# Spectral convolution: weight tiles of four frequencies, planes by pairs, one result buffer stored through GpSimd

### What is the reference?

```python
def _gn(v, G=32, eps=1e-5):
    g = v.reshape(B_, G, C_ // G, H_, W_)
    m = jnp.mean(g, axis=(2, 3, 4), keepdims=True)
    s = jnp.var(g, axis=(2, 3, 4), keepdims=True)
    return ((g - m) / jnp.sqrt(s + eps)).reshape(v.shape)
...
x_freq = jnp.fft.rfft2(x, norm='ortho')
x_seg = x_freq[:, :, :n_heads * mpx, :].reshape(Bn, C, n_heads, mpx, freq_W)
w = weights_real.astype(jnp.complex64) + 1j * weights_imag.astype(jnp.complex64)
out_top = jnp.einsum('bihxy,hioxy->bohxy', x_seg, w)
out_top = out_top.reshape(Bn, cout, n_heads * mpx, freq_W)
out_freq = jnp.pad(out_top, ((0, 0), (0, 0), (0, freq_H - n_heads * mpx), (0, 0)))
x_out = jnp.fft.irfft2(out_freq, s=(Hn, Wn), norm='ortho')
return x_out + bias
...
x = x + _L0_conv_ref(_gn(x), ...)
```

### What was edited?

A weight slot now holds the weights of four kx rows and all channels, so each row of a transfer is 4 x 65 fp32 numbers, 1,040 bytes in place of 520; there are half as many weight transfers of twice the size. Planes come two kx rows at a time, into two slots. The turned plane has one slot, built in five pieces of 13 ky. There is one result buffer in place of two, and GpSimd's queue stores it in one transfer; the layout of `g_spectrum` is changed to match. The first weights are loaded in four pieces as the input ring comes free, and ScalarE's queue takes half of the first planes. The input of the inverse stage is loaded one turn earlier, and its first spectrum rows except the last two kx before the last store has landed.

```diff
+    WK = 4
...
+    W_PIECES = 4
...
-        g_dram = nc.dram_tensor("g_spectrum", (KX, 2, CO, B * KY), fp32, kind="Internal").ap()
+        g_dram = nc.dram_tensor("g_spectrum", (KX, CO, 2, B * KY), fp32, kind="Internal").ap()
...
-        wring = ctx.enter_context(nc.sbuf_tensor("wring", [P, 2 * CO * 2 * KY], fp32))
-        arena = ctx.enter_context(nc.sbuf_tensor("arena", [P, 3 * KY * KG * B + 2 * 2 * B * KY], fp32))
+        wring = ctx.enter_context(nc.sbuf_tensor("wring", [P, 2 * CO * WK * KY], fp32))
+        arena = ctx.enter_context(nc.sbuf_tensor("arena", [P, 4 * 2 * KY * B], fp32))
...
+        planes = arena[:, 0:3 * PLANE // 2].rearrange("p (s k g y b) -> p s k g y b", s=3, k=2, g=BG, y=KY)
+        first_planes = arena[:, 0:PLANE].rearrange("p (k g m) -> p k g m", k=KG, g=BG)
+        g_st = arena[:, 3 * PLANE // 2:2 * PLANE].rearrange("p (n y) -> p n y", y=KY)
+        g3 = wring[:, WT:2 * WT].rearrange("p (s o b y) -> p s o b y", s=2, o=OQ, b=B)
+        v16 = arena[:, 0:2 * CH * H].bitcast(fp16).rearrange("p (s v b h m) -> p s v b h m", s=2, v=2, b=CB, h=H0)
...
-            def load_w(t_head, x0, slot, parts=2):
-                for r, w in enumerate((w_real, w_imag)[:parts]):
-                    src = w.rearrange("h i o x y -> h i o (x y)")[bass.ds(t_head, 1), :, :, bass.ds(x0 * KY, 2 * KY)]
-                    sp.dma_start(w_sb[C * r:C * r + C, slot], src.rearrange("h i o m -> (h i) o m"))\
-                        .then_inc(w_loaded[slot], 16)
+            def load_w(t_head, x0, slot, o=slice(0, CO)):
+                src = w_real.rearrange("h i o x y -> h i o (x y)")[bass.ds(t_head, 1), :, o, bass.ds(x0 * KY, WK * KY)]
+                sp.dma_start(w_sb[0:C, slot, o], src.rearrange("h i o m -> (h i) o m")).then_inc(w_loaded[slot], 16)
...
-            def load_planes(q, h):
-                src = f_dram[bass.ds(q, 1), :, :, h * KG:h * KG + KG].rearrange("q r c k g m -> (q r c) (k g m)")
-                sp.dma_start(planes[:, h].rearrange("p k g y b -> p (k g y b)"), src).then_inc(pl_loaded[h], 16)
+            def load_planes(q, m):
+                src = f_dram[bass.ds(q, 1), :, :, 2 * m:2 * m + 2].rearrange("q r c k g m -> (q r c) (k g m)")
+                sp.dma_start(planes[:, m % 2].rearrange("p k g y b -> p (k g y b)"), src).then_inc(pl_loaded[m % 2], 16)
...
-            def store_g(i, m):
-                copied = (i * BODY2 + m + 1) * G_ACT
-                sp.wait_ge(g_dve, copied)
-                sp.wait_ge(g_act, copied)
-                if isinstance(i, int) and i == 0 and m == 0:
-                    sp.wait_ge(bias_added, 1)
-                for k in range(2):
-                    dst = g_dram[bass.ds((i * BODY2 + m) * 2 + k, 1)].rearrange("k r o m -> (k o) r m")
-                    src = g_st[CO * k:CO * k + CO, m % 2].rearrange("p (r b) y -> p r (b y)", r=2)
-                    sp.dma_start(dst, src).then_inc(g_stored[m % 2], 16)
+                src = f_dram[0, 0, c, 0:KG, g].rearrange("c k g m -> c k (g m)")
+                sp.dma_start(first_planes[c, :, g].rearrange("p k g m -> p k (g m)"), src).then_inc(pl_loaded[0], 16)
+            def load_g3(i, s, k=slice(0, KX)):
+                for o in range(OQ):
+                    for r in range(2):
+                        src = g_dram[k, bass.ds(i * OQ + o, 1), r].rearrange("k o m -> k (o m)")
+                        dst = g3[2 * k.start + r:2 * k.stop:2, s, o].rearrange("p b y -> p (b y)")
+                        sp.dma_start(dst, src).then_inc(g3_loaded[s], 16)
             end = NH - 1
-            for j in range(BODY1 - 4):
+            for j in range(BODY1 - XR):
                 refill(end, j)
-            load_w(0, 0, 0)
             for n in range(2):
                 sp.wait_ge(f_stored[n], 32 * (UNITS // BI - BG) // 2)
             load_first(slice(0, FIRST_C), slice(0, BG))
-            for j in range(BODY1 - 4, BODY1):
+            for j in range(BODY1 - XR, BODY1):
                 refill(end, j)
-            load_w(0, 2, 1)
+                if j % 2:
+                    n = (j - (BODY1 - XR)) // 2
+                    load_w(0, 0, 0, slice(n * CO // W_PIECES, (n + 1) * CO // W_PIECES))
             sp.wait_ge(f_stored[0], 32 * UNITS // BI // 2)
             sp.wait_ge(f_stored[1], 32 * (UNITS // BI // 2 - 1))
...
-            load_planes(0, 1)
+            load_w(0, WK, 1)
...
+                if not (last and m > 1):
                     sp.wait_ge(mix_done, (i * BODY2 + m + 1) * GPQ)
-                if not (last and m >= BODY2 - 2):
-                    load_w(head, x0, m % 2, parts=1)
-                elif m == BODY2 - 2:
-                    load_x3(0, 0)
-                    load_x3(0, 1, 0, UB // 2)
+                    load_planes(*((i, m + 2) if m < 2 else (i + 1, m - 2)))
                 if m % 2 and not last:
-                    load_planes(i + 1, m // 2)
-                store_g(i, m)
+                    load_w(head, x0 + m // 2 * WK, m // 2)
+                elif m == 1:
+                    for j in range(XS3):
+                        load_x3(0, j)
...
+            sp.wait_ge(mix_done, NQ * GPQ)
+            load_g3(0, 0, slice(0, KX - 2))
+            sp.wait_ge(g_stored, 16 * NQ)
+            load_g3(0, 0, slice(KX - 2, KX))
...
+            def store_g(i, m):
+                copied = (i * BODY2 + m + 1) * G_ACT
+                pool.wait_ge(g_dve, copied)
+                pool.wait_ge(g_act, copied)
+                if isinstance(i, int) and i == 0 and m == 0:
+                    pool.wait_ge(bias_added, 1)
+                dst = g_dram[bass.ds((i * BODY2 + m) * 2, 2)].rearrange("k o r m -> (k o) (r m)")
+                pool.dma_start(dst, g_st[:, :, :].rearrange("p n y -> p (n y)")).then_inc(g_stored, 16)
+            for m in range(BODY2):
+                store_g(0, m)
+            with pool.Fori(1, ITER2) as i:
+                for m in range(BODY2):
+                    store_g(i, m)
...
-                piece = w_sb[:, m % 2, n * CO // WP:(n + 1) * CO // WP]
+                eighth = m % 2 * WP + n
+                piece = w_sb[:, m // 2, eighth * CO // 8:(eighth + 1) * CO // 8]
...
+            def build(i, m, n):
+                if n == 0:
+                    wait_planes(i, m)
+                wait(dve, mix_done, (i * BODY2 + m - 1) * GPQ + n + 1 if not (isinstance(i, int) and i + m == 0) else 0)
+                y = slice(n * GK, n * GK + GK)
+                nc.vector.tensor_scalar(planes[0:C, 2, :, :, y].rearrange("p k g y b -> p (k g) (y b)"),
+                                        planes[C:P, m % 2, :, :, y].rearrange("p k g y b -> p (k g) (y b)"),
+                                        -1.0, None, ALU.mult).then_inc(pl_dve, 1)
...
-                wait(dve, g_stored[m % 2], i * 64 + (m // 2) * 32)
+                wait(dve, g_stored, (i * BODY2 + m) * 16)
                 dve.wait_ge(mix_done, (i * BODY2 + m) * GPQ + 1)
-                dst = g_st[:, m % 2, :, 0:GK].rearrange("p n y -> p y n")
...
+                for n in range(GPQ):
+                    if not (last and m == BODY2 - 1):
+                        build(*((i, m + 1) if m + 1 < BODY2 else (i + 1, 0)), n)
+                    if n < WP and not (first and m == 0):
+                        weight_max(i, m, n)
...
+            def load_imag(head, x0, slot, o=slice(0, CO)):
+                src = w_imag.rearrange("h i o x y -> h i o (x y)")[bass.ds(head, 1), :, o, bass.ds(x0 * KY, WK * KY)]
+                act.dma_start(w_sb[C:P, slot, o], src.rearrange("h i o m -> (h i) o m")).then_inc(w_loaded[slot], 16)
+            def load_first(c, g):
+                src = f_dram[0, 1, c, 0:KG, g].rearrange("c k g m -> c k (g m)")
+                dst = first_planes[C + c.start:C + c.stop, :, g].rearrange("p k g m -> p k (g m)")
+                act.dma_start(dst, src).then_inc(pl_loaded[0], 16)
+            def imag_piece(j):
+                act.wait_ge(t_done, ((NH - 1) * BODY1 + j + 1) * QUADS)
+                act.wait_ge(bn_done, ((NH - 1) * BODY1 + j + 1) * QUADS)
+                n = (j - (BODY1 - XR)) // 2
+                load_imag(0, 0, 0, slice(n * CO // W_PIECES, (n + 1) * CO // W_PIECES))
+            def border(j):
+                if j == BODY1 - XR:
+                    for n in range(2):
+                        act.wait_ge(f_stored[n], 32 * (UNITS // BI - BG) // 2)
+                    load_first(slice(0, FIRST_C), slice(0, BG))
+                elif j > BODY1 - XR and j % 2 == 0:
+                    imag_piece(j - 1)
+            steps_of(act, step, border)
+            imag_piece(BODY1 - 1)
+            act.wait_ge(f_stored[0], 32 * UNITS // BI // 2)
+            act.wait_ge(f_stored[1], 32 * (UNITS // BI // 2 - 1))
+            load_first(slice(FIRST_C, C), slice(0, BG - 1))
+            act.wait_ge(f_first, 16)
+            load_first(slice(FIRST_C, C), slice(BG - 1, BG))
+            act.wait_ge(f_stored[1], 32 * (UNITS // BI // 2 - 1) + 16)
+            load_imag(0, WK, 1)
...
```

(183 more changed lines are left out.)

### Where does the old version spend its time?

How to read it: one execution, slowest core, us unless ns; L and a number is a source line. 1 busy time by engine, 2 the same in 40 slices (tenths; PEclk the granted TensorE clock), 3 DMA queues, 4 the chain that set the end, 5 groups by cost and what they waited for, 6 DMA issues and landing times.

```text
span 2931.3 us, 73915 instructions
## 1 busy us (share of the span) xinstructions
PE 2416.1 (82%) x31616; PEld 2333.1 (80%) x31616; DVE 1599.6 (55%) x2262; ACT 1095.4 (37%) x1122; POOL 305.0 (10%) x1241
## 2 busy tenths in 40 slices
PE   7999999999999917556557556658998898998989
PEld 7999999999999917556457456648997798887978
DVE  5555555555555314544544544446775676766757
ACT  2444444444444404333333333322332232322323
POOL 2323332323332200000000000000000000000000
PEclk9999999999999958777768777769999999999999
DMA  6666776666776799999999999998999999999998
GB/s 198 196 190 195 227 215 199 192 192 194 226 217 196 168 211 266 301 294 329 297 291 317 308 297 312 302 281 315 382 373 341 341 367 352 370 338 340 374 345 304
DMA packets 519827, 817.18 MB, mean 279 GB/s; under 512 B 9184, under 2 KB 271328, under 8 KB 501088
## 3 DMA queue, kind: packets, MB, share of 16 engines
q1 hardware_dynamic: 396128, 748.20, 80.6%
q10 hardware_dynamic: 123360, 63.90, 9.2%
HBM read 541.53 MB, written 270.53 MB: 277 GB/s over the span
## 4 chain that ended last, share of the span: by engine, by line
PE 66%; DMA 15%; SPq 10%; DVE 5%; issue 3%; ACT 0%; POOL 0%; DVEq 0%; ACTq 0%; POOLq 0%
PE ps L947 17%; PE ps L854 16%; PE ps L867 16%; PE ps L959 13%; DMA g_spectrum<-arena 12%; SPq L314 7%; DVE small L595 5%; PE ps L922 3%; DMA wring<-L_conv_weights_imag_dram 1%; PE ps L881 1%; SPq L288 1%; PE ps L883 1%; SPq L332 1%; PE ps L882 1%; DMA f_spectrum<-arena 0%
## 5 line engine op out<-in xcount | busy, mean ns | idle before, releaser
L922 PE MATMUL ps<-arena,wring 128*64 128x64 f32 x8320 | 527.5, 302 | 399.2 <-DVE small L595 208.6
L922 PEld LDWEIGHTS ps<-arena,wring 128*64 128x64 f32 x8320 | 519.9, 221 | 406.8 <-issue 390.5
L947 PE MATMUL ps<-tab,arena 128*64 128x128 f32 x8192 | 520.2, 280 | 88.1 <-issue 59.2
L947 PEld LDWEIGHTS ps<-tab,arena 128*64 128x64 f32 x8192 | 455.3, 140 | 117.7 <-issue 91.7
L833 ACT ACTIVATE arena<-ps,small 128x1024 f16<-128x1024 f32 x256 | 285.0, 1113 | 679.7 <-PE ps L947 679.7
L854 PE MATMUL ps<-tab,wring 128*128 128x128 f32 x4096 | 537.8, 277 | 1.5 <-issue 1.5
L752 ACT ACTIVATE arena<-ps,stat 128x390 f32<-128x390 f32 (+1 forms) x384 | 342.1, 891 | 492.9 <-PE ps L867 492.8
L867 PE MATMUL ps<-tab,arena 128*128 128x130 f32 x4096 | 522.0, 275 | 0.0
L696 DVE SCALAR_TENSOR_TENSOR arena<-ps,small,arena 128x1024 f16<-128x1024 f32 x256 | 328.7, 1284 | 336.8 <-ACT arena L833 336.8
L854 PEld LDWEIGHTS ps<-tab,wring 128*128 128x128 f32 x4096 | 495.2, 193 | 1.7 <-issue 1.7
L867 PEld LDWEIGHTS ps<-tab,arena 128*128 128x128 f32 x4096 | 489.7, 191 | 0.1
(11 more groups left out here) (34 smaller groups left out, 397.5 us busy)
## 6 DMA issues: line engine op xcount, KB each, us to landing
wring<-in_x_dram SPq DMA_DIRECT2D x128, 1024.0 KB, 14.7
out_dram<-wring SPq DMA_DIRECT2D x63, 2048.0 KB, 15.7
wring<-L_conv_weights_real_dram SPq DMA_DIRECT2D x32, 2080.0 KB, 23.8
g_spectrum<-arena SPq DMA_DIRECT2D x64, 1040.0 KB, 20.7
arena<-g_spectrum SPq DMA_DIRECT2D x64, 1040.0 KB, 16.1
f_spectrum<-arena SPq DMA_DIRECT2D x30, 2080.0 KB, 12.8
arena<-f_spectrum SPq DMA_DIRECT2D x15, 4160.0 KB, 34.8
wring<-L_conv_weights_imag_dram ACTq DMA_DIRECT2D x30, 2080.0 KB, 26.2
```

The source lines that it names most:

```text
L922: ins = nc.tensor.matmul(ps_g[(m * GPQ + n) % 4][C * k:C * k + C, y], w_sb[:, m % 2, :, k * KY + n * GK + y], planes[:, s::2 - s, 2 * (m % ...
L947: ins = nc.tensor.matmul(ps_v[n % 2][KH * r:KH * r + KH, b, :, o], g3[:, s, o, n * CB + b, r:r + KH], table.rearrange("p (h m) -> p h m", ...
```

### How fast was the old version?

| what | value |
|---|---|
| median of 3 runs | 2934.17 us |
| profiled execution: time, span | 2933.31 us, 2931.3 us |
| PE busy, share of the span | 2416.1 us, 82% |
| VectorE, ScalarE, GpSimd busy | 1599.6, 1095.4, 305.0 us |
| 1150 to 1900 us (mixing): PE busy, granted clock, DMA rate | 445.27 us, 0.75, 306 GB/s |
| 2150 to 2931 us (inverse): PE busy, granted clock, DMA rate | 716.30 us, 0.95, 349 GB/s |

### What happened to the run time?

The kernel after the change takes 3167.97 us (median of four runs, 3164.12 to 3170.02) against 2932.84 us before: a ratio of 1.08, with a 95% interval of 1.0782 to 1.0819. It is slower by 235 us.

The account below looks back on a forecast made before the run. The prediction took the mixing stage, about 900 us, to be bound by the DMA engines. From 2934 us it took 105 for wider rows, added 30 for friction and took 23 at the borders: about 2836 us, range 2770 to 2930.

Parts of the forecast that it names:

- A turn closes in about 25 us, and friction eats 30 us.: Mixing stage, single result buffer: a turn closes in about 25 us, close to the DMA bound; 30 us allowed for friction.
- 14 us foretold: Mixing stage: a 2 MB store, 22.9 us in the chain before, was given 14 us in its own queue.
- the sum: Mixing turn: ScalarE's four copies of 1.69 us and three fifths of a 3.67 us build, 9 us, plus issue and store.
- The wider weight rows save about 105 us.: Mixing stage: 1040 B packets take about 13 ns from 131,072 packets over 16 engines, near 105 us.
- the 57 estimated: Weight loads in mixing: estimated 57 ns per 1040 B packet, between bounds of 48 ns and 70 ns (no gain).
- the prediction's working: Mixing stage: time saved per packet, times 131,072 packets over 16 engines, taken as all in the bound stage.
- A slower result would come from a store that keeps its 22.9 us beside two loading queues, a turn of 34 us.: Mixing stage, strongest way to slower: 32 turns add about 190 us, time near 3070 us; slower given 0.16.
- The start of mixing gains 15 us, since the last unit's store no longer waits behind weights.: Border into mixing: the last unit's store waited 26 us behind weights; weights in pieces start earlier, worth perhaps 15 us.
- The inverse stage begins some 8 us sooner after mixing.: Border from mixing to inverse stage: the inverse begins some 8 us earlier.
- the sign that had been foretold: Whole kernel: faster, given 0.80, from 2934 to about 2836 us.

### Why was the prediction wrong?

The main cause of the slowdown is the order of VectorE's work behind the single result buffer. VectorE's copy of the first of a turn's five groups must wait for the previous store, and the four weight maxima stood behind that copy, with PE's last group waiting for them. Store 14 us, copy 1.7, maxima and pieces of the turned plane 11.7, PE's last group 3.4, ScalarE's last copy 1.7 and about 1 us of hand-over follow one another in each turn: some 33 us (mixing took 1052 us for 32 turns) in place of 27 (863 us). With the four maxima put ahead of the copy, and nothing else changed, the kernel took 2941.6 us in place of 3168.0.

- *A turn closes in about 25 us, and friction eats 30 us.* This is the step that failed. The store was sized rightly: 14 us foretold, 13.9 us measured. For the time between the landing of a store and the next store the sum held only ScalarE's copies and its share of the turned plane, 9 us. It left out the way through VectorE and PE: the four maxima of 2.3 us, which were on the chain that ended last before the change too, but only once in two turns, and PE's last group, which waits for them. From landing to next store were 19 us, not 9. With the maxima ahead of the copy the turns that go from store to store took 22.5 to 28.8 us, so the rest of the sum was near. Other turns then waited for planes, with the DMA engines full (a share of 1.00); the mean of 26.4 us (845 us for 32 turns) is thus not the loop's alone, and its nearness to 25 is partly chance.
- *The wider weight rows save about 105 us.* The direction was right, the size too high. At first the saving was hidden behind the longer turn. With both faults mended (the maxima ahead of the copy, and the first spectrum load split into 48 and 16 rows) a packet of 1,036 bytes took 59.1 ns, near the 57 estimated, and going back to rows of 520 bytes, two transfers for each weight tile, cost 55 us (2882.6 to 2937.2). Part of that, how much is open, is ScalarE's wait for the issue of the second transfer on its own queue, 155.7 us in 600. What was too large is the step from packets to time of the stage. A narrow packet took 37.9 ns there, two of them 16.7 ns more than a wide one; by the prediction's working, on 131,072 wide packets over 16 engines, that would be 137 us. But with the narrow rows the times of all packets added up to 1.08 of the time of 16 engines. They overlap, so time taken off a packet need not come off the stage in full.
- *A slower result would come from a store that keeps its 22.9 us beside two loading queues, a turn of 34 us.* The length of the turn was nearly met, by another cause, which is luck: the store was quick and the DMA engines had time to spare, at 254 GB/s. The time of near 3070 us does not follow from its own terms: 2934 and 190, less the 23 at the borders, are 3101.
- *The start of mixing gains 15 us, since the last unit's store no longer waits behind weights.* Right, and more than foretold: that store started at 1040.4 us in place of 1065.6, and the first mixing matmul came 26 us earlier. No run takes the parts of this change apart.
- *The inverse stage begins some 8 us sooner after mixing.* This failed too: the gap between them grew by 67 us. The first load of the spectrum was split into 62 and 2 rows, and the 62 came at 53 GB/s while all compute engines stood still. With 48 and 16 rows alone the kernel took 3094.1 us, 74 us less.

With both mended the change gave 2882.6 us (2854.9 to 2888.0), about 50 us less than before it: the sign that had been foretold, and half the size. That a second result buffer would have cured the order as well is only argued, from the kernel before, whose copy waited for the store of two turns earlier; beside the wider tiles it wasn't tried.

### What carries over to other kernels?

When two buffers become one, write down everything that lies between the release of the buffer and its next use on every engine, not on the busiest alone; work that needs no buffer but stands behind its wait in one engine's program is now in the loop, and moving it ahead of the wait took it out of the loop here. When a transfer is split to start a part of it early, split it into row counts that all engines can share, such as the 48 and 16 here, and look at the DMA share of the window, not only at the start time. A shorter cost per byte showed here only once the loop of waits was shorter than the transfers. And a saving per packet is not yet a saving of the stage where packets of several queues overlap.

### What did the hardware show that was not expected?

Loads of 62 rows of 8,320 bytes moved 53 GB/s with a DMA share of 0.13, which is two engines of sixteen; the queue needed 9.7 us for each transfer of 504 KB, and a split into 48 and 16 rows took the whole gap from 96 to 25 us. The Trainium skill, "DMA: Bandwidth & Descriptors", in its section "Why a DMA increments its semaphore by 16 and not by 1", says that a transfer is dealt to the largest number of engines, up to 16, that divides the length of the slowest dimension on both sides. For 62 that is two, and the trace agrees: 0.13 of 16 engines are 2.1, and from 2142 to 2178 us two packets are under way 98% of the time.

A 2 MB store issued by GpSimd occupied that engine for 0.53 us and landed in 13.9 us (median) with two other queues at work, and it landed in 11.9 us when the DMA engines were at 321 GB/s.

The time of a packet is not fixed: 1,036 bytes took 50.7 ns in the kernel whose DMA engines were 0.73 busy, and 59.1 ns in the one where they were 0.99 busy. Added up, the packets' times can exceed the time of 16 engines (1.09 in the mixing stage before the change), so packets overlap, and a nanosecond saved on each packet need not be saved in the stage.

A queue can hold the engine that issues on it: with two transfers of 520-byte rows issued one behind the other, the second issue took 20.6 us, and the instruction behind it in ScalarE's program began only when it was done.
